# Inverse chunk sums as two half-precision parts in a four-engine attention pipeline

## The chip, the cores and the metric

The kernel runs on one core of a Trainium2 chip. Its engines work side by side, each on its own list of instructions in the order in which the code issues them, and wait for each other with semaphores: TensorE (PE; PEld is its weight load), VectorE (DVE), ScalarE (ACT), GpSimd (POOL) and SyncE (SP), which issues the DMAs. The metric is the device time of one execution in microseconds (us), the median of several runs.

## The reference

Two gated layers on x of shape 4 x 1024 x 128. Layer 0's attention, cut to what matters here (softmax is taken over each chunk of 64 keys, and the chunks are added up):

```python
xn = _layernorm(x, axis=-1)
h = _dynamic_conv(xn, w_kgen, b_kgen, w_conv, b_conv)
q = (h @ w_q.T)   # 16 heads of 64
k, v = h @ w_k.T, h @ w_v.T   # 4 heads of 64, each used by four query heads
kc = k.reshape(B, NH, C, SPLIT, HD)   # C = 16 chunks of SPLIT = 64 keys
scores = jnp.einsum('bhqd,bhckd->bhcqk', q, kc) * scale
w = jax.nn.softmax(scores.astype(jnp.float32), axis=-1)
chunk_out = jnp.einsum('bhcqk,bhckd->bhcqd', w, vc)
sum_w = w.sum(axis=-1, keepdims=True)
out = (chunk_out * sum_w).sum(axis=2) / (sum_w.sum(axis=2) + 1e-09)
...
x = x + (out @ w_o.T) * _silu(_L0_ffn_ref(xn, ...))
```

Layer 1 (causal attention, 16 experts with the best four mixed) follows and isn't touched.

## The kernel before, in words

Layer 0's attention is cut into 128 **slots** (`SLOTS`): one slot is one query head with one half (512) of the 1024 queries of one of the 4 batches. All 1024 keys are handled in 8 **units** `u` of 128 keys. Keys are permuted, so that a row within a unit belongs to a chunk.

For a slot h the work is spread over several turns of a loop that each engine runs by itself over h; the order within a turn is written out by hand, and an engine never goes out of its order. The names, with the line of their main instruction:

- `scores(h, t)` (L1326, L1327): TensorE computes small scores of 128 queries and all keys, two products side by side in the halves of the array. `maxima` (L877, VectorE) reduces them to one maximum per chunk. They are two slots ahead.
- `turn_maxima` (L1337, TensorE) turns the maxima round, `max_rows` (L588, ScalarE) copies them into rows of `q2`. One slot ahead.
- `turned_scores(h, u)` (L1349, L1350, TensorE): scores with keys on the partitions, two products into one of two banks; `exps(h, u)` (L596, ScalarE) takes the exponential into the slot's weights.
- `sum_units(h, u)` (L414, GpSimd): seven additions that sum a slot's eight units (`att_t`); each but the first waits for the one before. `q_rest` (L403, GpSimd) makes the second half-precision part of a later slot's queries, after `q_leading` (L577, L578, ScalarE).
- For the slot before: `sum_chunks` (L1362, TensorE) adds within chunks, in four column groups; `invert` (L885, VectorE) takes the reciprocal `zinv` of 128 x 128; `spread_inverse` (L1372, TensorE) spreads it from chunks to rows with four fp32 products into a bank; `normalize` (L891, VectorE) multiplies the weights by it, two units at a time, four times a slot (two of them a turn later).
- `quarter(h, q)` calls `products` (L1384, TensorE) for the weights with the values of a pair of slots, fp32, two products side by side in column halves; four such quarters a turn.
- Even turns hold the projection of queries for a later pair (L1312) with `whole_queries` (L567, L568, ScalarE) and `output` (L621, ScalarE). Odd turns hold the output projection (L1401) and, in 12 of 32, a shared key or value projection (L1296, L1301) with its copies. `add_gated` (L899, L902) adds to the residual once in 16 turns.

An addition of the slot's sum can't start before the exponential of its unit, the chunk sums not before the seventh addition, the spread not before the inverse, and the normalization not before the spread.

Of the kernel before, what the change touches and what calls it, by code (L numbers as in the profile page):

```python
# [18 lines left out]
def gated_layers(nc, x_in, w_q, w_k, w_v, w_o, w_kgen, b_kgen, w_conv, b_conv,  # L19
# [18 lines left out]
    F16_MAX = 65504.0  # L38

# [9 lines left out]
    with ctx:  # L49
# [29 lines left out]
        row_chunks = sb("row_chunks", [P, 4, P])  # L79
        zinv = sb("zinv", [P, P])  # L80
        att_t = [sb(f"att_t{i}", [P, 8, P]) for i in range(2)]
# [34 lines left out]
        def named(*names):  # L116
# [27 lines left out]
        st_psum, e_ready, sum_step, sum_ready, z_psum, zinv_ready, zb_psum, p_ready = named(  # L144
            "st_psum", "e_ready", "sum_step", "sum_ready", "z_psum", "zinv_ready", "zb_psum", "p_ready")
# [218 lines left out]
        def _(pool):  # L364
# [53 lines left out]
            for h in range(-4, SLOTS):  # L418
                if 0 <= h + 3 < SLOTS:
                    q_rest(h + 3)  # L420
                if h >= 0:
                    sum_units(h, 1)
# [60 lines left out]
        def _(act):  # L483
# [131 lines left out]

            def output(k):
# [169 lines left out]
        def _(dve):  # L786
# [133 lines left out]
            for i in range(2):  # L920
                nc.vector.tensor_reduce(chunk_rows[:, i * 16:(i + 1) * 16], ident[:].rearrange("p (c r) -> p c r", c=16), AX,
                                        ALU.add)
# [14 lines left out]
            for j in range(4):  # L937
                last = nc.vector.tensor_copy(row_chunks[:, j, :].rearrange("p (c r) -> p c r", c=16),
# [872 lines left out]
```

## Time and profile before

| | us |
|---|---|
| median of 3 runs (lowest, highest) | 2749.67 (2749.22, 2751.02) |
| the profiled execution | 2752.93 |
| its span in the trace | 2751.1 |
| TensorE busy | 2551.1 (93%) |
| VectorE busy | 2212.0 (80%) |
| ScalarE busy | 1801.9 (65%) |
| GpSimd busy | 1632.5 (59%) |

The slots of layer 0 run from about 150 to 1628 us; layer 1 takes the rest. A timeline row gives the start in us from the span's beginning, the busy time, the engine, the source line, the tiles written and read, the shape, and how many instructions were merged; in brackets the engine's idle time before and who ended it. Ends of matmuls are modelled and overlap the next one, so the distance of two starts (the pitch) tells what one costs. An fp32 product appears as two records.

### The profile page before, as it was taken

The page shows a single profiled execution, that of the slowest core. Times are in us where ns is not written, and L with a number is a line of the kernel's source. Part 1 is how long each engine was busy: PE and PEld are TensorE (multiplying, and loading weights), DVE is VectorE, ACT ScalarE, POOL GpSimd, SP SyncE. Part 2 cuts the span into 40 slices and gives each one's busy share as a digit, 9 for nine tenths or more (in the row PEclk, how much of TensorE's full clock was granted, in tenths as well). Part 3 has the DMA queues.
Part 4 walks back from the last instruction along what each step waited for, and adds up shares of the span by engine and source line. Part 5 has one row for each costly group of instructions (what it writes and reads, how often), then busy time and mean ns, then how long its engine had stood idle before and what let it go on. Part 6 is the DMA issues. An engine that isn't in the chain of part 4 may idle for free.

```text
span 2751.1 us, 46532 instructions
## 1 busy us (share of the span) xinstructions
PE 2551.1 (93%) x15572; PEld 1187.4 (43%) x15572; DVE 2212.0 (80%) x2559; ACT 1801.9 (65%) x3519; POOL 1632.5 (59%) x1411
## 2 busy tenths in 40 slices
PE   5989999999999999999999975999996889898987
PEld 3334444444344444344443434677771334343433
DVE  5378999898998989989889965788884777777775
ACT  4566666666666666666666634888884666656663
POOL 1088898888988889888888950000001554555455
PEclk9989999999999999999999985999996999999999
DMA  3000000000000000000000002000000000000000
GB/s 86 11 1 1 1 1 1 1 1 1 1 1 1 1 1 1 1 1 1 1 1 1 1 8 61 1 0 0 0 1 0 1 1 9 1 8 1 9 1 9
DMA packets 25879, 15.87 MB, mean 6 GB/s; under 512 B 8392, under 2 KB 23768, under 8 KB 25688
## 3 DMA queue, kind: packets, MB, share of 16 engines
q1 hardware_dynamic: 25688, 13.43, 1.9%
q8 instruction: 107, 1.75, 0.3%
q14 instruction: 84, 0.69, 0.1%
HBM read 11.33 MB, written 2.10 MB: 5 GB/s over the span
## 4 chain that ended last, share of the span: by engine, by line
PE 81%; DVE 8%; ACT 5%; issue 4%; POOL 1%; DMA 0%; SPq 0%; ACTq 0%; DVEq 0%; POOLq 0%
PE ps L1384 17%; PE ps L1349 8%; PE ps L1350 7%; PE ps L1326 6%; PE ps L1372 4%; PE ps L1647 4%; PE ps L1312 2%; PE ps L1539 2%; PE ps L1541 2%; PE ps L1540 2%; PE ps L1525 2%; PE ps L1527 2%; PE ps L1526 2%; PE ps L1401 2%; DVE negm L1107 2%
## 5 line engine op out<-in xcount | busy, mean ns | idle before, releaser
L414 POOL TENSOR_TENSOR att_t<-att_t,big 128x512 f32<-128x512 f32 x768 | 986.8, 1285 | 119.7 <-ACT big L596 10.2
L596 ACT ACTIVATE big<-ps 128x512 f32<-128x512 f32 x1024 | 556.3, 594 | 293.9 <-PE ps L1350 290.8
L877 DVE TENSOR_REDUCE negm<-ps 128x16 f32<-128x1024 f32 x512 | 617.8, 1207 | 37.5 <-PE ps L1327 36.3
L891 DVE TENSOR_TENSOR big<-big,ps 128x1024 f32<-128x1024 f32 x512 | 610.8, 1215 | 31.9 <-PE ps L1372 31.0
L1384 PE MATMUL ps<-big 128*64 128x512 f32 x2048 | 496.6, 606 | 1.4 <-DVE big L891 1.4
L1349 PE MATMUL ps<-qhi,kst 128*128 128x512 f16 x1024 | 392.7, 384 | 5.6 <-ACT big L596 4.8
L1350 PE MATMUL ps<-q,kst 128*128 128x512 f16 x1024 | 390.1, 381 | 0.0
L455 POOL TENSOR_TENSOR att_t<-att_t,big 128x512 f32<-128x512 f32 (+3 forms) x256 | 232.7, 935 | 168.7 <-ACT big L737 167.6
L737 ACT ACTIVATE big<-ps 128x512 f32<-128x512 f32 (+3 forms) x384 | 178.8, 490 | 171.1 <-PE ps L1634 100.2
L1107 DVE TENSOR_REDUCE negm<-ps 128x1 f32<-128x128 f32 (+7 forms) x256 | 189.7, 753 | 81.1 <-PE ps L1610 76.7
L437 POOL MEMSET wq_dup<- 128x64 f32 x1 | 0.2, 152 | 423.7 <-DVE big L1064 423.7
L403 POOL TENSOR_TENSOR q<-big,qhi 64x512 f16<-64x512 f32 x128 | 147.7, 1154 | 169.1 <-ACT qhi L578 168.6
L588 ACT ACTIVATE q<-ps 32x128 f16<-32x128 f32 x512 | 137.0, 268 | 156.2 <-PE ps L1337 151.7
L1384 PEld LDWEIGHTS ps<-big 128*64 128x64 f32 x2048 | 124.9, 136 | 208.3 <-issue 174.9
L1326 PE MATMUL ps<-kst,qhi 64*128 64x512 f16 x512 | 198.5, 388 | 11.7 <-DVE negm L877 11.7
L885 DVE RECIPROCAL zinv<-ps 128x128 f32<-128x128 f32 x128 | 122.6, 958 | 99.6 <-PE ps L1362 99.6
L1327 PE MATMUL ps<-big,qhi 64*128 64x512 f16 x512 | 198.5, 388 | 0.0
L1349 PEld LDWEIGHTS ps<-qhi,kst 128*128 128x128 f16 x1024 | 100.3, 98 | 216.6 <-issue 107.4
L1048 DVE TENSOR_TENSOR big<-big 128x1024 f16<-128x1024 f32 x128 | 155.9, 1218 | 30.3 <-ACT big L691 30.3
L1539 PE MATMUL ps<-vbd,big 128*128 128x128 f16 x1024 | 178.1, 219 | 2.0 <-DVE big L1048 2.0
L1541 PE MATMUL ps<-vbd,big 128*128 128x128 f16 x1024 | 178.1, 219 | 0.0
L1064 DVE SCALAR_TENSOR_TENSOR big<-ps,big 128x128 f32<-128x128 f32 (+1 forms) x512 | 146.3, 345 | 37.7 <-PE ps L1541 37.4
(233 smaller groups left out, 4774.7 us busy)
## 6 DMA issues: line engine op xcount, KB each, us to landing
x_sb<-in_L_attn_hidden_states SPq DMA_DIRECT2D x4, 512.0 KB, 5.2
big<-in_L_ffn_W SPq DMA_DIRECT2D x8, 256.0 KB, 3.1
big<-in_L_ffn_w SPq DMA_DIRECT2D x1, 2048.0 KB, 9.7
out_x<-x_sb SPq DMA_DIRECT2D x4, 512.0 KB, 3.3
big<-in_L_attn_Wqkv SPq DMA_DIRECT2D x1, 768.0 KB, 7.3
big<-in_L_attn_w_q SPq DMA_DIRECT2D x1, 512.0 KB, 5.6
big<-in_L_attn_w_o SPq DMA_DIRECT2D x1, 512.0 KB, 6.6
vcur<-in_positions SPq DMA_DIRECT2D x2, 256.0 KB, 3.9
```

Of the source, the lines that this page charges most:

```text
L414: last = nc.gpsimd.tensor_tensor(w, e[:, 0] if u == 1 else w, e[:, u], ALU.add)
L455: last = nc.gpsimd.tensor_tensor(total[:, c0:BANK], total[:, c0:BANK], unit[:, c0:BANK], ALU.add)
L596: nc.scalar.activation(weights_of(h)[:, u, :], ps[:, 2 + u % 2, :], ACT.Exp).then_inc(e_ready, 1)
L877: nc.vector.tensor_reduce(negm[h % 2][:, t, 0:16], s_ps.rearrange("p (u c r) -> p c u r", u=U, c=NCH), mybir.AxisListType.XY, ALU.max, neg ...
L891: nc.vector.tensor_tensor(e, e, ps[:, 5, :].unsqueeze(1).to_broadcast([P, 2, BANK]), ALU.mult).then_inc(p_ready, 1)
L1107: nc.vector.tensor_reduce(negm[t // HALF][:, t % HALF, 16 * m:16 * m + 1], src, AX, ALU.max, negate=True).then_inc(s1_max, 1)
L1326: nc.tensor.matmul(ps[:, 0, :], qhi[i][0:D, tile], kst[0:D, g, 0:BANK], start=True, stop=True)
L1349: nc.tensor.matmul(dst, kst[:, g, u * P:(u + 1) * P], qhi[i][:, cols], start=True, stop=False)
L1350: nc.tensor.matmul(dst, kst2[:, g, u * P:(u + 1) * P], q2[i][:, cols], start=False, stop=True).then_inc(st_psum, 1)
L1384: last = nc.tensor.matmul(ps[m * D:(m + 1) * D, 4, :], V[:, g, u, :], weights_of(2 * k + m)[:, u, :], start=(u == 0), stop=(u == U - 1))
L1539: nc.tensor.matmul(dst, hi, w_hi, start=(f == 0), stop=False)
L1541: last = nc.tensor.matmul(dst, lo, w_hi, start=False, stop=(f == F1 // P - 1))
```

## The change

The inverse `zinv` is no longer spread in fp32. ScalarE casts it to half precision (`leading_inverse` into `zinv_hi`), VectorE subtracts that from `zinv` (`rest_inverse` into `zinv_lo`, half precision), and `spread_inverse` adds two products of each quarter, with selectors in half precision. To keep within half precision's range `chunk_rows` and `row_chunks` are each scaled by 1/64 (`SPREAD`), once at the beginning. `spread_inverse` waits for the second part, the reciprocal for the part of the slot before, and both new operations for the spread of the slot before.

Besides, the four loops are written in another order. TensorE: the turned scores, before in four places (0 and 1, 2 and 3, 4 and 5, 6 and 7), stand in six (0; 1 and 2; 3 and 4; 5; 6; 7), the four product quarters in three places (0; 1 and 2; 3), the chunk sums ahead of quarters 1 and 2. ScalarE: as the diff shows. VectorE: the last normalization of the slot two back moved behind the reciprocal. GpSimd: the first addition stands ahead of the query rest. The calls of `fill` at the beginning keep their place (they do nothing from slot 0 on).

```diff
+    SPREAD = 64.0
...
-        row_chunks = sb("row_chunks", [P, 4, P])
+        row_chunks = sb("row_chunks", [P, 4, P], F16)
         zinv = sb("zinv", [P, P])
+        zinv_hi = sb("zinv_hi", [P, P], F16)
+        zinv_lo = sb("zinv_lo", [P, P], F16)
...
             for h in range(-4, SLOTS):
+                if h >= 0:
+                    sum_units(h, 1)
                 if 0 <= h + 3 < SLOTS:
                     q_rest(h + 3)
                 if h >= 0:
-                    sum_units(h, 1)
                     sum_units(h, 2)
...
+            def leading_inverse(h):
+
+                act.wait_ge(zinv_ready, h + 1)
+                if h:
+                    act.wait_ge(zb_psum, h)
+                nc.scalar.copy(zinv_hi[:], zinv[:]).then_inc(zhi_ready, 1)
+
...
                 here = 0 <= h < SLOTS
-                if 0 <= h + 1 < SLOTS:
-                    max_rows(h + 1)
-                if 0 <= h + 3 < SLOTS:
-                    q_leading(h + 3)
+                late = 0 <= h - 1 < SLOTS
...
-                fill(h, 0)
-                fill(h, 1)
                 if here:
                     exps(h, 0)
+                if 0 <= h + 1 < SLOTS:
+                    max_rows(h + 1)
+                if here:
                     exps(h, 1)
+                if 0 <= h + 3 < SLOTS:
+                    q_leading(h + 3)
+                if h < 0:
+                    fill(h, 0)
+                    fill(h, 1)
+                if here:
                     exps(h, 2)
+                if late:
+                    leading_inverse(h - 1)
+                if h % 2 == 0 and pair_left(h) is not None:
+                    output(pair_left(h))
+                if here:
                     exps(h, 3)
                     exps(h, 4)
                     exps(h, 5)
+                    exps(h, 6)
+                if pair_asked(h) is not None:
+                    whole_queries(pair_asked(h))
                 if shared_of(h) is not None:
                     copy_shared(h)
-                if h % 2 == 0 and pair_left(h) is not None:
-                    output(pair_left(h))
                 if here:
-                    exps(h, 6)
                     exps(h, 7)
-                if pair_asked(h) is not None:
-                    whole_queries(pair_asked(h))
-                fill(h, 2)
-                fill(h, 3)
+                if h < 0:
+                    fill(h, 2)
+                    fill(h, 3)
...
                 dve.wait_ge(z_psum, h + 1)
                 if h:
+                    dve.wait_ge(zlo_ready, h)
+                nc.vector.reciprocal(zinv[:], z_ps).then_inc(zinv_ready, 1)
+
+            def rest_inverse(h):
+
+                dve.wait_ge(zhi_ready, h + 1)
+                if h:
                     dve.wait_ge(zb_psum, h)
-                nc.vector.reciprocal(zinv[:], z_ps).then_inc(zinv_ready, 1)
+                nc.vector.tensor_tensor(zinv_lo[:], zinv[:], zinv_hi[:], ALU.subtract).then_inc(zlo_ready, 1)
...
+                do(nc.vector.tensor_reduce(chunk_rows[:, i * 16:(i + 1) * 16], ident[:].rearrange("p (c r) -> p c r", c=16), AX,
+                                           ALU.add))
+                do(nc.vector.tensor_scalar(chunk_rows[:, i * 16:(i + 1) * 16], chunk_rows[:, i * 16:(i + 1) * 16], 1.0 / SPREAD,
+                                           None, ALU.mult))
...
-                last = nc.vector.tensor_copy(row_chunks[:, j, :].rearrange("p (c r) -> p c r", c=16),
-                                             wide(ident[:, 32 * j:32 * j + 16], P // 16))
+                last = nc.vector.tensor_scalar(row_chunks[:, j, :].rearrange("p (c r) -> p c r", c=16),
+                                               wide(ident[:, 32 * j:32 * j + 16], P // 16), 1.0 / SPREAD, None, ALU.mult)
...
                     invert(h - 1)
+                if later:
+                    normalize(h - 2, 3)
+                if late:
+                    rest_inverse(h - 1)
                 if more:
                     maxima(h + 2, 2)
...
             def spread_inverse(h):
-                pe.wait_ge(zinv_ready, h + 1)
+                pe.wait_ge(zlo_ready, h + 1)
                 if h:
                     pe.wait_ge(p_ready, h * 4)
                 for j in range(4):
-                    last = nc.tensor.matmul(ps[:, 5, j * P:(j + 1) * P], row_chunks[:, j, :], zinv[:], start=True, stop=True)
+                    dst = ps[:, 5, j * P:(j + 1) * P]
+                    nc.tensor.matmul(dst, row_chunks[:, j, :], zinv_hi[:], start=True, stop=False)
+                    last = nc.tensor.matmul(dst, row_chunks[:, j, :], zinv_lo[:], start=False, stop=True)
                 last.then_inc(zb_psum, 1)
...
                 if here:
                     turned_scores(h, 0)
-                    turned_scores(h, 1)
                 if 0 <= h + 1 < SLOTS:
                     turn_maxima(h + 1)
+                quarter(h, 0)
                 if more:
                     scores(h + 2, 1)
-                fill(h, 0)
-                quarter(h, 0)
+                if h < 0:
+                    fill(h, 0)
+                if here:
+                    turned_scores(h, 1)
+                    turned_scores(h, 2)
+                if late:
+                    sum_chunks(h - 1)
...
                 quarter(h, 2)
-                if late:
-                    sum_chunks(h - 1)
```

TensorE, before, from `turn_maxima` of a turn to the spread of the inverse:

```order
L1337 MATMUL ps<-ident,negm 128x128
L1326 MATMUL ps<-kst,qhi 128x512
L1327 MATMUL ps<-big,qhi 128x512
L1384 MATMUL ps<-big 64x512 x6
L1362 MATMUL ps<-att_t,chunk_rows 32x128 x4
L1326 MATMUL ps<-kst,qhi 128x512
L1327 MATMUL ps<-big,qhi 128x512
L1349 MATMUL ps<-qhi,kst 128x512
L1350 MATMUL ps<-q,kst 128x512
L1349 MATMUL ps<-qhi,kst 128x512
L1350 MATMUL ps<-q,kst 128x512
L1372 MATMUL ps<-zinv,row_chunks 128x128 x4
```

The same engine after the change, again from `turn_maxima` (L1372 now; L1361 and L1362 are the small scores, L1384 and L1385 the turned ones, L1397 the chunk sums, L1421 the products, two rows for one quarter):

```order
L1372 MATMUL ps<-ident,negm 128x128
L1421 MATMUL ps<-big 64x512 x2
L1361 MATMUL ps<-kst,qhi 128x512
L1362 MATMUL ps<-big,qhi 128x512
L1384 MATMUL ps<-qhi,kst 128x512
L1385 MATMUL ps<-q,kst 128x512
L1384 MATMUL ps<-qhi,kst 128x512
L1385 MATMUL ps<-q,kst 128x512
L1397 MATMUL ps<-att_t,chunk_rows 32x128 x4
L1421 MATMUL ps<-big 64x512 x4
L1361 MATMUL ps<-kst,qhi 128x512
```

One quarter of products stands ahead of the small scores, turned scores 1 and 2 and the chunk sums follow, and two quarters come behind the chunk sums.

VectorE, before, one turn from its first maximum to its last operation for the slots (L877 maxima, L885 reciprocal, L891 normalization of two units):

```order
L877 TENSOR_REDUCE negm<-ps 128x16
L891 TENSOR_TENSOR big<-big,ps 128x1024 x2
L877 TENSOR_REDUCE negm<-ps 128x16
L885 RECIPROCAL zinv<-ps 128x128
L877 TENSOR_REDUCE negm<-ps 128x16
L891 TENSOR_TENSOR big<-big,ps 128x1024
L877 TENSOR_REDUCE negm<-ps 128x16
L891 TENSOR_TENSOR big<-big,ps 128x1024
```

VectorE after the change (L897 maxima, L905 reciprocal, L912 the new subtraction, L918 normalization), one turn likewise:

```order
L897 TENSOR_REDUCE negm<-ps 128x16
L918 TENSOR_TENSOR big<-big,ps 128x1024
L897 TENSOR_REDUCE negm<-ps 128x16
L905 RECIPROCAL zinv<-ps 128x128
L918 TENSOR_TENSOR big<-big,ps 128x1024
L912 TENSOR_TENSOR zinv_lo<-zinv,zinv_hi 128x128
L897 TENSOR_REDUCE negm<-ps 128x16
L918 TENSOR_TENSOR big<-big,ps 128x1024
L897 TENSOR_REDUCE negm<-ps 128x16
L918 TENSOR_TENSOR big<-big,ps 128x1024
```

The second of the two normalizations behind the first maximum moved behind the reciprocal, and the new subtraction follows it, ahead of the turn's third maximum.

## Rows read from the trace of the kernel before

**Rows 1.** Busy us (x instructions) by engine, granted clock, DMA share, GB/s: most slots.

```profile
200.00:1600.00 1400.00, 1394.17 (x7758) 581.77 (x7750) 1261.72 (x1135) 935.24 (x1942) 1223.16 (x968) 1.00 0.00 1
```

**Rows 2.** Timeline, TensorE, one slot: start us, us, what, count.

```profile
906.77 0.39 PE L1349 MATMUL ps<-qhi,kst 128*128 128x512 f16 x1
...
907.64 0.27 PE L1337 MATMUL ps<-ident,negm 128*128 128x128 f32 x1
...
908.17 2.79 PE L1384 MATMUL ps<-big 128*64 128x512 f32 x12
910.89 0.43 PE L1362 MATMUL ps<-att_t,chunk_rows 128*32 128x128 f32 x8
911.25 0.39 PE L1326 MATMUL ps<-kst,qhi 64*128 64x512 f16 x1
...
911.57 0.39 PE L1349 MATMUL ps<-qhi,kst 128*128 128x512 f16 x1
...
912.45 1.11 PE L1372 MATMUL ps<-zinv,row_chunks 128*128 128x128 f32 x8
913.39 0.38 PE L1349 MATMUL ps<-qhi,kst 128*128 128x512 f16 x1
...
914.35 0.39 PE L1326 MATMUL ps<-kst,qhi 64*128 64x512 f16 x1
...
916.91 1.08 PE L1384 MATMUL ps<-big 128*64 128x512 f32 x4
917.93 0.39 PE L1349 MATMUL ps<-qhi,kst 128*128 128x512 f16 x1
```

**Rows 3.** Timeline, GpSimd, the same slot: query rest and additions.

```profile
910.40 1.16 POOL L403 TENSOR_TENSOR q<-big,qhi 64x512 f16<-64x512 f32 x1 [0.82 <-ACT qhi L578]
911.58 1.27 POOL L414 TENSOR_TENSOR att_t<-big 128x512 f32<-128x512 f32 x1
912.99 8.38 POOL L414 TENSOR_TENSOR att_t<-att_t,big 128x512 f32<-128x512 f32 x6
```

**Rows 4.** Timeline, TensorE, half-precision products of 128 columns in layer 1.

```profile
1803.90 0.22 PE L1539 MATMUL ps<-vbd,big 128*128 128x128 f16 x1
...
1805.24 0.38 PE L1525 MATMUL ps<-kst,vbd 128*128 x1
```

**Rows 5.** Timeline, ScalarE, the slot of rows 2.

```profile
909.71 0.62 ACT L578 CAST qhi<-big 64x512 f16<-64x512 f32 x1
...
912.22 1.09 ACT L596 ACTIVATE big<-ps 128x512 f32<-128x512 f32 x2 [0.78 <-PE ps L1350]
```

**Rows 6.** Timelines, end of the slots: GpSimd's six additions, TensorE's chunk sums.

```profile
1615.93 8.37 POOL L414 TENSOR_TENSOR att_t<-att_t,big 128x512 f32<-128x512 f32 x6 [0.48 <-ACT big L596]
...
1624.35 0.42 PE L1362 MATMUL ps<-att_t,chunk_rows 128*32 128x128 f32 x8 [1.23 <-POOL att_t L414]
```

**Rows 7.** Timeline, VectorE, the slot of rows 2.

```profile
911.39 0.96 DVE L885 RECIPROCAL zinv<-ps 128x128 f32<-128x128 f32 x1 [0.33 <-PE ps L1362]
912.26 1.16 DVE L877 TENSOR_REDUCE negm<-ps 128x16 f32<-128x1024 f32 x1
...
918.19 2.34 DVE L891 TENSOR_TENSOR big<-big,ps 128x1024 f32<-128x1024 f32 x2
920.45 1.22 DVE L877 TENSOR_REDUCE negm<-ps 128x16 f32<-128x1024 f32 x1
```

**Rows 8.** One line (ns min/median/max), then timelines of VectorE and GpSimd, layer 1.

```profile
L902 DVE TENSOR_TENSOR x_sb<-x_sb,vbd x8: 691/693/1297, 369.4 to 1641.7; 128x512 f32<-128x512 f32 x8
...
2290.34 0.28 DVE L1107 TENSOR_REDUCE negm<-ps 128x1 f32<-128x128 f32 x1
2290.65 1.26 DVE L1097 TENSOR_TENSOR kst<-hcur_odd,kst 64x512 f16<-64x512 f32 x1
...
2290.64 0.72 POOL L455 TENSOR_TENSOR att_t<-att_t,big 128x256 f32<-128x256 f32 x1 [6.48 <-ACT big L737]
...
2291.33 0.91 POOL L455 TENSOR_TENSOR att_t<-att_t,big 128x128 f32<-128x128 f32 x1
```

More of the change, by code:

```diff
@@ L142, in gated_layers @@
         s_psum, s_max, mt_psum, mt_ready = named("s_psum", "s_max", "mt_psum", "mt_ready")
-        st_psum, e_ready, sum_step, sum_ready, z_psum, zinv_ready, zb_psum, p_ready = named(
-            "st_psum", "e_ready", "sum_step", "sum_ready", "z_psum", "zinv_ready", "zb_psum", "p_ready")
+        st_psum, e_ready, sum_step, sum_ready, z_psum, zinv_ready, zhi_ready, zlo_ready, zb_psum, p_ready = named(
+            "st_psum", "e_ready", "sum_step", "sum_ready", "z_psum", "zinv_ready", "zhi_ready", "zlo_ready", "zb_psum",
+            "p_ready")
         pv_psum, o_ready, y_psum, prod_ready, x_ready = named(
@@ L920, in _ @@
             for i in range(2):
-                nc.vector.tensor_reduce(chunk_rows[:, i * 16:(i + 1) * 16], ident[:].rearrange("p (c r) -> p c r", c=16), AX,
-                                        ALU.add)
+                do(nc.vector.tensor_reduce(chunk_rows[:, i * 16:(i + 1) * 16], ident[:].rearrange("p (c r) -> p c r", c=16), AX,
+                                           ALU.add))
+                do(nc.vector.tensor_scalar(chunk_rows[:, i * 16:(i + 1) * 16], chunk_rows[:, i * 16:(i + 1) * 16], 1.0 / SPREAD,
+                                           None, ALU.mult))
             variance(0, 0)
@@ L966, in _ @@
                     normalize(h - 2, 2)
-                    normalize(h - 2, 3)
                 if more:
                     maxima(h + 2, 1)
-                fill(h, 0)
+                if h < 0:
+                    fill(h, 0)
                 if late:
                     invert(h - 1)
+                if later:
+                    normalize(h - 2, 3)
+                if late:
+                    rest_inverse(h - 1)
                 if more:
                     maxima(h + 2, 2)
-                fill(h, 1)
+                if h < 0:
+                    fill(h, 1)
                 if late:
@@ L983, in _ @@
                     keys_rest(h)
-                fill(h, 2)
-                fill(h, 3)
+                if h < 0:
+                    fill(h, 2)
+                    fill(h, 3)
                 if h % 2 and pair_left(h) is not None and pair_left(h) % (NH // 2) == NH // 2 - 1:
@@ L1444, in _ @@
                     turned_scores(h, 0)
-                    turned_scores(h, 1)
                 if 0 <= h + 1 < SLOTS:
                     turn_maxima(h + 1)
+                quarter(h, 0)
                 if more:
                     scores(h + 2, 1)
-                fill(h, 0)
-                quarter(h, 0)
+                if h < 0:
+                    fill(h, 0)
+                if here:
[3 more added lines that the diff above has]
+                    sum_chunks(h - 1)
                 quarter(h, 1)
                 quarter(h, 2)
-                if late:
-                    sum_chunks(h - 1)
                 if more:
                     scores(h + 2, 2)
-                fill(h, 1)
+                if h < 0:
+                    fill(h, 1)
                 if here:
-                    turned_scores(h, 2)
                     turned_scores(h, 3)
+                    turned_scores(h, 4)
                 if late:
@@ L1464, in _ @@
                 if here:
-                    turned_scores(h, 4)
                     turned_scores(h, 5)
@@ L1468, in _ @@
                     scores(h + 2, 3)
+                if here:
+                    turned_scores(h, 6)
                 if shared_of(h) is not None:
@@ L1474, in _ @@
                     queries(h)
-                fill(h, 2)
-                if here:
-                    turned_scores(h, 6)
-                    turned_scores(h, 7)
+                if h < 0:
+                    fill(h, 2)
+                quarter(h, 3)
                 if 0 <= h + 3 < SLOTS:
                     scores(h + 3, 0)
-                fill(h, 3)
-                quarter(h, 3)
+                if here:
+                    turned_scores(h, 7)
+                if h < 0:
+                    fill(h, 3)
             for b in range(B):
```

## The prediction

> **What bounds the kernel now.** I read first the table of busy time by stretch. From 200 to 1600 us, inside the 128 slots of layer 0's attention, TensorE is busy 1394 of 1400 us at a granted clock of 1.00, VectorE 1262, GpSimd 1223, ScalarE 935 [rows 1]. TensorE sets the pace there, and two engines stand close behind. Then the timeline of one slot without shared work, engine by engine. TensorE: the slot that starts at 906.77 ends at 917.93, 11.16 us, with no idle time [rows 2]. The reader is to see the pitches, from start to start: two turned scores .87, or .88 behind the small scores; transposition and small scores together .53, small scores alone .32, so the transposition .21; three products 2.72 and one alone 1.02, so .85 for each further one and .17 for a run; chunk sums .36; the spread of the inverse .94. GpSimd: 1.18 from the query rest to the first addition, 1.41 to the next, 8.38 for six, and the query rest comes again: 10.97 of the 11.16 us [rows 3]. The six depend on each other, with some .15 between them.
>
> **The products of the inverse.** Four fp32 products (.94) become eight of 128 columns in half precision. Of that shape 24 stand between 1803.90 and 1805.24, .056 each, each with its own weights [rows 4]. Eight take .45: minus .49 a slot. The bound above is that the fp32 pitch stays (.94, no gain); I take .45, since shape and type are the same.
>
> **The order on TensorE.** The instructions use the array in four cuts: whole (turned scores, transposition, projections, spread), two row halves (small scores), two column halves (products), four column quarters (chunk sums). Leaving a cut has a price: two turned scores take .88 ahead of the spread and .96 ahead of small scores [rows 2], .08 to .10; a run of products costs .17 over its parts. Before, a slot has two runs of products and three exits from the whole cut; afterwards three runs (one, two and one products) and four exits. That gives back .17 + .10. The slot without waits is 11.16 - .49 + .27 = 10.94; the unrounded starts give a little less, and I take **10.9**, between 10.8 (no price for the fourth exit) and 11.0 (half-precision products dearer behind the new neighbours). TensorE's time alone thus promises .26 x 128 = 33 us, not .49 x 128 = 63.
>
> **The chain through GpSimd.** The chunk sums now stand 2.94 after the slot's start (.43 + .21 + 1.02 + .32 + .96); before it was 910.89 - 906.77 = 4.12. And the first addition of a slot needs the exponential of turned score 1, which moved from the head of the slot behind a product and the small scores, to 1.98. An exponential begins .65 behind its matmul (911.57 to 912.22), takes .60 (two take 1.09, overlapped), and GpSimd starts .07 behind ScalarE (909.71 + .62 to 910.40) [rows 2, 3, 5]. So the first addition starts at 1.98 + 1.32 = 3.30, the query rest at 4.60, the second addition at about 5.77, the last one ends 8.38 later, at 14.15, and the chunk sums can start .05 behind that (1615.93 + 8.37 to 1624.35) [rows 6]: 14.20. If the slot lasted 10.9, TensorE arrives at 10.9 + 2.94 = 13.84 and **waits about .35**; if it lasted over 11.3, it doesn't wait.
>
> **The new operations.** ScalarE's cast of the leading part waits for the reciprocal; behind it stand the copy of an output and exponential 3. The third exponential, ahead of it, comes behind two casts of .62, at 4.4; the new cast, at most .62 (64x512) [rows 5], is over by 5.6, and exponential 3 isn't possible before 5.49 + .65: hidden. Without that cover it would cost .6 a slot.
>
> On VectorE the reciprocal starts .49 behind the chunk sums (910.89 to 911.39), the next operation .87 behind it, and a normalization takes 1.13 [rows 2, 7]. So the subtraction for the second part is asked for 2.49 behind the chunk sums: at 5.43 in a slot without a wait. Its price: 512 columns take .69 and 1024 take 1.21, so 128 take about .30; a 128-column reduction took .28 [rows 7, 8]. VectorE has room for that. Behind it wait a maximum, with it the small scores, and TensorE's spread.
>
> But it reads two tiles of SBUF, and so does GpSimd nearly all the time. Such meetings are in the trace [rows 8]. A VectorE subtraction of 64x512 that began .01 after a GpSimd addition took 1.26 instead of .69: it ended at 2291.91, .55 after that addition (2290.64 + .72); the next addition, of only 128 columns, which had begun at 2291.33, lasted .91, until .32 after that subtraction. In layer 0 the addition to the residual, normally .693, once took 1.297. So one waits until the other's instruction is over, and whoever asked first comes next. The Trainium skill, page "SBUF — State Buffer", section "Who interferes with whom", states this as a rule: a VectorE instruction with two SBUF inputs and a GpSimd instruction that reads SBUF exclude each other for a whole instruction, and the second to issue blocks. The rows agree (1.26 against .69). Counting the .30 alone leads to the first rival below.
>
> So the phase decides. In a slot without a wait the subtraction asks at 5.43, during the query rest (4.60 to 5.76), comes next, works some .16 (the part of .30 that is left behind a wait, as .55 of .69), and holds the second addition up by about .07. The spread is due at 6.37 (2.94 + .36 + 1.87 + .32 + .88): no loss. That .07 makes the next slot's wait 14.27 - 13.84 = .43. There the subtraction asks at 5.43 + .43 = 5.86, while the second addition began at 5.77: it loses the race by about .1, gets in when that addition ends (7.05), and is done at 7.21. The spread starts .05 later, at 7.26 instead of 6.37: **.89**, the chain's .43 in it. The maximum behind the subtraction ends some 1.15 later, at 8.36; the small scores 3, due at 7.26 + .45 + .53 = 8.24, start some .2 late. This slot lasts 10.9 + .89 + .2 = 12.0, so the next one has no wait, and the game begins anew. Shared projections (odd slots) make the odd slot the long one anyway: odd slots lose, even ones pass.
>
> **The sum.** A pair of slots without shared work takes 10.9 + 12.0 = 22.9 against 2 x 11.16 = 22.3, .55 more; shared work adds the same on both sides. Some 62 of the 64 pairs run like this: plus 34. Outside the slots only a few small VectorE operations come in, early, whose results are wanted at the first slots: nothing. The profiled execution took 2752.93 (span 2751.1), 3.3 above the median of 2749.67; the sum gives 2787 for it, and 2749.67 + 34, rounded down, **2783** as median.
>
> **Rivals.** (1) The subtraction passes in odd slots too. It loses by about .1 only, and that hangs on the 10.9: at 11.0 the wait shrinks until it comes before the second addition. Then a pair lasts 2 x 10.9 + .43 = 22.2 instead of 22.3, minus 6 us, **2744**; with a slot of 11.0 it is 0, with a chain .2 shorter minus 18. For it: the margin is as small as some roundings. Against it: the pitches are read from rows that repeat in slot after slot. (2) Only TensorE counts: 21.8 a pair, minus 34 us, **2716**. For it: [rows 1] show TensorE alone without idle time. Against: GpSimd's 10.97 of 11.16 [rows 3], and its first addition now comes later and its sum is wanted earlier. (3) The subtraction loses in every slot: 24.0 a pair, plus 1.7 x 64 = 109, **2859**. It needs that an addition comes ahead of a VectorE instruction that asked before it; the row of 2291.33 speaks against it.
>
> **How the numbers follow.** Forecast .62, with its own range 2766 to 2796: a slot of 10.8 to 11.0 gives .2 a pair either way, 12 us. Rival 1 .27, rival 2 .05, rival 3 .04, others .02. The whole range, 2738 to 2796, leaves out rivals 2 and 3, the lower part of rival 1 and the edges, about .18. A change of .2% (5.5 us) is about what a measurement can tell from none. Faster: rival 2 and most of rival 1, .22; same: the rest of rival 1, .10; slower: the forecast, rival 3 and the others, .68.
>
> **What would show it.** Slots' starts in the timeline alternate between about 10.9 and 12.0 apart (those without shared work); the eight half-precision products take .45; TensorE waits at the chunk sums for GpSimd and at the spread for the subtraction, in odd slots alone; the subtraction lasts .3 to .6 in even slots and over 1 in odd ones. Wrong it is if the subtraction is short in nearly all slots (rival 1), if TensorE is as busy as before (rival 2), or if all lose (rival 3); the step most at risk is the race of 5.86 against 5.77.

## The result, and the profile after

The changed kernel takes **2841.64 us** (2838.62 to 2843.49, four runs) against 2750.35 for the kernel before on the same chip: a ratio of 1.0331 with a 95% interval of 1.0315 to 1.0347, 91 us slower. The forecast of 2783 had the direction; the time lies 46 us above the top of the range.

The table of busy time by stretch, 200 to 1600 us of the changed kernel, in the columns of [rows 1]:

```profile
200.00:1600.00 1400.00, 1300.27 (x7285) 473.52 (x7285) 1363.23 (x1181) 929.45 (x1944) 1138.73 (x909) 1.00 0.00 1
```

VectorE is now the engine with the most busy time: 1363 of 1400 us instead of 1262, while TensorE fell from 1394 to 1300. This busy time contains waiting: the 114 new subtractions in the stretch take 193.5 us, and at .28 each, as the last one shows below, they would take 32. The shares by engine of the chain that ended last, from the page of the changed kernel:

```profile
PE 56%; DVE 29%; issue 8%; ACT 5%; POOL 1%; DMA 0%; SPq 0%; ACTq 0%; DVEq 0%; POOLq 0%
```

In the kernel before, TensorE held 81% of that chain and VectorE 8%. Where VectorE's time goes, its timeline shows, two slots in a row (it answers to [rows 7]; in brackets idle time before):

```profile
930.75 1.16 DVE L918 TENSOR_TENSOR big<-big,ps 128x1024 f32<-128x1024 f32 x1
931.83 1.74 DVE L912 TENSOR_TENSOR zinv_lo<-zinv,zinv_hi 128x128 f16<-128x128 f32 x1
933.49 1.21 DVE L897 TENSOR_REDUCE negm<-ps 128x16 f32<-128x1024 f32 x1
...
941.68 0.96 DVE L905 RECIPROCAL zinv<-ps 128x128 f32<-128x128 f32 x1
942.55 1.16 DVE L918 TENSOR_TENSOR big<-big,ps 128x1024 f32<-128x1024 f32 x1
943.63 1.75 DVE L912 TENSOR_TENSOR zinv_lo<-zinv,zinv_hi 128x128 f16<-128x128 f32 x1
```

VectorE runs nearly without a pause from one slot to the next: from subtraction (L912) to subtraction 931.83 to 943.63, **11.80 us**. The subtraction alone holds it from 931.83 to 933.49. But VectorE doesn't set this pace alone. The critical chain through the same slot, each piece released by the one before (start, us, what):

```profile
931.91 1.66 DVE zinv_lo L912
933.57 1.14 DVE negm L897
...
934.76 0.39 PE ps L1361
...
941.26 0.40 PE ps L1397 x8
...
942.55 1.16 DVE big L918
943.71 1.67 DVE zinv_lo L912
```

It is a loop through two engines: the maximum stands behind the subtraction, the small scores (L1361) wait for that maximum, TensorE works on to the chunk sums (L1397), and VectorE's reciprocal, normalization and next subtraction follow. Once the loop is longer than TensorE's own work in a slot (10.82 us, below), whatever the subtraction waits more lengthens the slot. GpSimd in the second of these slots (answers to [rows 3]):

```profile
941.60 1.30 POOL L418 TENSOR_TENSOR att_t<-big 128x512 f32<-128x512 f32 x1 [1.10 <-ACT big L601]
942.85 1.15 POOL L407 TENSOR_TENSOR q<-big,qhi 64x512 f16<-64x512 f32 x1
943.97 1.26 POOL L418 TENSOR_TENSOR att_t<-att_t,big 128x512 f32<-128x512 f32 x1
```

The subtraction asks at 943.63, .37 before the query rest ends (942.85 + 1.15 = 944.00), and doesn't get in there. The second addition, which stands right behind, goes ahead at its normal 1.26, to 945.23; the subtraction ends at 945.38. So it is in nearly every slot: 119 of the 128 subtractions ask during a query rest, and each of the 119 ends only behind the addition that follows. The row of its source line (ns min/median/max):

```profile
L912 DVE TENSOR_TENSOR zinv_lo<-zinv,zinv_hi x128: 280/1748/2053, 147.0 to 1712.6; 128x128 f16<-128x128 f32 x128
```

110 of the 128 last over 1.6 us. The .28 is the last slot of all, when GpSimd had no work left. TensorE (answers to [rows 2]):

```profile
926.88 0.27 PE L1372 MATMUL ps<-ident,negm 128*128 128x128 f32 x1
...
933.63 0.23 PE L1408 MATMUL ps<-zinv_hi,row_chunks 128*128 128x128 f16 x1 [0.66 <-DVE zinv_lo L912]
933.69 0.22 PE L1409 MATMUL ps<-zinv_lo,row_chunks 128*128 128x128 f16 x1
...
934.03 0.22 PE L1409 MATMUL ps<-zinv_lo,row_chunks 128*128 128x128 f16 x1
934.08 0.38 PE L1384 MATMUL ps<-qhi,kst 128*128 128x512 f16 x1
...
938.25 0.38 PE L1384 MATMUL ps<-qhi,kst 128*128 128x512 f16 x1
...
938.68 0.27 PE L1372 MATMUL ps<-ident,negm 128*128 128x128 f32 x1
...
941.19 0.43 PE L1397 MATMUL ps<-att_t,chunk_rows 128*32 128x128 f32 x8
```

The eight half-precision products take .45, from 933.63 to 934.08; the .66 ahead of them is the wait for the subtraction. The waits by line, 200 to 1600 us (us in total, times, longest):

```profile
PEld ps L1408 <- DVE zinv_lo L912: 131.7, 113, 1.5
...
PE ps L1408 <- DVE zinv_lo L912: 76.2, 113, 1.0
...
PEld ps L1397 <- POOL att_t L418: 1.3, 3, 0.4
```

The predicted wait of TensorE for GpSimd at the chunk sums is all but absent (1.3 us). Transpositions (L1372) start 11.80 to 11.85 apart over slots without shared work (938.68 - 926.88 here), and 12.7 over those with a shared key; before, it was 11.16 to 11.19 and 12.05. So slots lost about .66 each against before, and 128 x .66 = 84 of the 91 us; none alternates. (That TensorE's wait is .66 too is chance: against a slot without the wait, 10.82 below, the loss is .98.) The rest stands in nine slots with the next batch's convolution, which lost 1.5 to 1.6: there two more VectorE instructions ask about 1.06 before the end of a GpSimd addition and wait for it, L878 with two SBUF inputs (2.14 us instead of 1.28) and L873 with one (1.61 instead of .81).

### The profile page after: what moved, and what is told of

It is laid out like the page before. It is cut to its first block, busy times and chain, and to the rows that moved or that the text cites. A ratio compares the mean times of both kernels' runs of the same rounds, so it can differ in the third digit from the quotient of the medians.

```text
span 2836.8 us, 47045 instructions
## 1 busy us (share of the span) xinstructions
PE 2537.4 (89%) x15572; PEld 1102.2 (39%) x15572; DVE 2408.0 (85%) x2689; ACT 1855.1 (65%) x3647; POOL 1622.3 (57%) x1411
## 3 DMA queue, kind: packets, MB, share of 16 engines
q8 instruction: 107, 1.75, 0.2%
## 4 chain that ended last, share of the span: by engine, by line
PE 56%; DVE 29%; issue 8%; ACT 5%; POOL 1%; DMA 0%; SPq 0%; ACTq 0%; DVEq 0%; POOLq 0%
DVE negm L897 8%; PE ps L1421 7%; DVE zinv_lo L912 7%; DVE big L918 6%; PE ps L1384 5%; PE ps L1385 4%; PE ps L1361 4%; PE ps L1690 3%; PE ps L1582 2%; PE ps L1584 2%; PE ps L1583 2%; PE ps L1568 2%; PE ps L1570 2%; PE ps L1569 2%; PE ps L1347 2%
## 5 line engine op out<-in xcount | busy, mean ns | idle before, releaser
L601 ACT ACTIVATE big<-ps 128x512 f32<-128x512 f32 x1024 | 583.6, 596 | 469.1 <-PE ps L1385 465.9
L897 DVE TENSOR_REDUCE negm<-ps 128x16 f32<-128x1024 f32 x512 | 621.9, 1215 | 30.9 <-PE ps L1362 29.1
L918 DVE TENSOR_TENSOR big<-big,ps 128x1024 f32<-128x1024 f32 x512 | 610.9, 1194 | 4.4 <-PE ps L1409 3.6
L1421 PE MATMUL ps<-big 128*64 128x512 f32 x2048 | 524.4, 612 | 2.2 <-DVE big L918 2.2
L1384 PE MATMUL ps<-qhi,kst 128*128 128x512 f16 x1024 | 395.4, 386 | 1.8 <-ACT big L601 1.0
L1385 PE MATMUL ps<-q,kst 128*128 128x512 f16 x1024 | 389.7, 381 | 0.0
L418 POOL TENSOR_TENSOR att_t<-big 128x512 f32<-128x512 f32 x128 | 165.7, 1294 | 156.0 <-ACT big L601 150.0
L1361 PE MATMUL ps<-kst,qhi 64*128 64x512 f16 x512 | 198.7, 388 | 28.5 <-DVE negm L897 18.2
L912 DVE TENSOR_TENSOR zinv_lo<-zinv,zinv_hi 128x128 f16<-128x128 f32 x128 | 213.9, 1671 | 0.4 <-ACT zinv_hi L626 0.4
L1361 PEld LDWEIGHTS ps<-kst,qhi 64*128 64x128 f16 x512 | 47.4, 92 | 400.7 <-issue 206.4
L1362 PE MATMUL ps<-big,qhi 64*128 64x512 f16 x512 | 198.7, 388 | 0.0
L1421 PEld LDWEIGHTS ps<-big 128*64 128x64 f32 x2048 | 113.4, 135 | 192.6 <-issue 184.4
```

The source lines that it names most:

```text
L418: last = nc.gpsimd.tensor_tensor(w, e[:, 0] if u == 1 else w, e[:, u], ALU.add)
L601: nc.scalar.activation(weights_of(h)[:, u, :], ps[:, 2 + u % 2, :], ACT.Exp).then_inc(e_ready, 1)
L897: nc.vector.tensor_reduce(negm[h % 2][:, t, 0:16], s_ps.rearrange("p (u c r) -> p c u r", u=U, c=NCH), mybir.AxisListType.XY, ALU.max, neg ...
L912: nc.vector.tensor_tensor(zinv_lo[:], zinv[:], zinv_hi[:], ALU.subtract).then_inc(zlo_ready, 1)
L918: nc.vector.tensor_tensor(e, e, ps[:, 5, :].unsqueeze(1).to_broadcast([P, 2, BANK]), ALU.mult).then_inc(p_ready, 1)
L1361: nc.tensor.matmul(ps[:, 0, :], qhi[i][0:D, tile], kst[0:D, g, 0:BANK], start=True, stop=True)
```

## The experiments

Theory 1: the subtraction, shut out by GpSimd, holds the slot up. Theory 2: the new orders make the slot long, and the wait only fills time that VectorE has. Each kernel is the changed one but for the edit shown.

**Without the subtraction.**

```diff
-                    rest_inverse(h - 1)
...
-                    last = nc.tensor.matmul(dst, row_chunks[:, j, :], zinv_lo[:], ...)
+                    last = nc.tensor.matmul(dst, row_chunks[:, j, :], zinv_none[:], ...)   # zeros
```

The spread and the next reciprocal wait for the cast instead.

> Left out: VectorE's subtraction; TensorE multiplies by a second part that is zero, so the eight products stay. Theory 1 (VectorE sets the pace, and 1.67 us of its 11.82 a slot are the subtraction, most of it waiting for GpSimd): VectorE is left with 10.15, so the next bound decides: GpSimd's chain, 11.3 a slot by the recorded working, .52 less than now in 128 slots, 2775 us; or TensorE alone, 10.9, 2724. Theory 2 (the new orders on TensorE make the slot long, and the subtraction's wait only fills time that VectorE has): 2840, no change.

Measured 2732.87 us, ratio to the kernel before .9936 (.9920 to .9953). Theory 2 is out. It is also less than the 2775 of GpSimd's chain in every slot: the slots beside one with a shared key take 10.82 us, and that one 12.09 instead of 12.05, so the chain delays only every other slot. The next two expectations charged that chain to every slot too, and their times came out lower as well.

**One input out of SBUF.**

```diff
-                nc.vector.reciprocal(zinv[:], z_ps).then_inc(zinv_ready, 1)
+                nc.vector.reciprocal(z_ps, z_ps).then_inc(zinv_ready, 1)
...
-                nc.scalar.copy(zinv_hi[:], zinv[:]).then_inc(zhi_ready, 1)
+                nc.scalar.copy(zinv_hi[:], z_ps).then_inc(zhi_ready, 1)
...
-                nc.vector.tensor_tensor(zinv_lo[:], zinv[:], zinv_hi[:], ALU.subtract)...
+                nc.vector.tensor_tensor(zinv_lo[:], z_ps, zinv_hi[:], ALU.subtract)...
```

The chunk sums' next writers on TensorE wait for the second part instead of the reciprocal.

> The reciprocal is written over the chunk sums in PSUM; cast and subtraction read it there, so the subtraction has one SBUF input instead of two. Nothing else changes. Theory 1 (two SBUF inputs shut out by GpSimd): the subtraction lasts .3 us instead of 1.7, the kernel is as fast as without a subtraction but for about .1 to .2 a slot: 2775 to 2795. Rival (what it waits for has nothing to do with where its inputs lie, for instance it waits for ScalarE's result or for a free output): 1.7 stays, 2840.

Measured **2730.99 us**, ratio .9928 (.9912 to .9945). The subtraction's source row:

```profile
L912 DVE TENSOR_TENSOR zinv_lo<-ps,zinv_hi x128: 269/277/293, 146.2 to 1604.6; 128x128 f16<-128x128 f32 x128
```

Never over .293 us, with GpSimd as busy as ever. The Trainium skill, page "SBUF — State Buffer", section "Who interferes with whom", says that a VectorE instruction with at most one SBUF input, outside the modes that use two ports, doesn't contend with GpSimd; the row agrees. The whole computation is in this kernel, and it is faster than both. So the second SBUF input costs 2841.6 - 2731.0 = 111 us, and everything else in the change gains 19. Its stretch from 200 to 1600 us, and three rows of TensorE:

```profile
200.00:1600.00 1400.00, 1371.30 (x7818) 515.91 (x7816) 1304.59 (x1261) 988.77 (x2077) 1226.08 (x977) 1.00 0.00 1
```

```profile
962.48 0.27 PE L1372 MATMUL ps<-ident,negm 128*128 128x128 f32 x1
...
973.30 0.27 PE L1372 MATMUL ps<-ident,negm 128*128 128x128 f32 x1
...
976.20 0.43 PE L1397 MATMUL ps<-att_t,chunk_rows 128*32 128x128 f32 x8 [0.32 <-POOL att_t L418]
```

A short slot takes 973.30 - 962.48 = 10.82. In the slot behind it, TensorE waits .32 at the chunk sums for GpSimd's last addition.

**Why the addition goes ahead.** The prediction let the subtraction in when the query rest ends. First, a wait that GpSimd doesn't need, so that the addition isn't there yet at that moment:

```diff
+                if u == 2:
+                    pool.wait_ge(q_ready, min(h + 4, SLOTS))
                 if u > 1:
                     pool.wait_ge(sum_step, ...)
```

> One wait more on GpSimd: the second addition of a slot waits until the query rest ahead of it has finished, though it doesn't need it, which puts the .145 us of a dependent pair between the two. Theory A (a VectorE instruction that waits gets in wherever GpSimd's next instruction is not yet there at the moment the running one ends): the subtraction lasts .35 to .5 instead of 1.75, VectorE loses 1.2 us of its slot, GpSimd's chain grows by .15; slots of about 11.4, 2790. Theory B (GpSimd's next goes ahead of a VectorE instruction of this kind in any case): subtraction 1.9, slots of 11.97, 2860.

Measured 2746.61 us, ratio .9985 (.9975 to .9994): one wait more on GpSimd saves 95 us. GpSimd's rows, then VectorE's:

```profile
1350.98 1.15 POOL L407 TENSOR_TENSOR q<-big,qhi 64x512 f16<-64x512 f32 x1
1352.27 2.69 POOL L420 TENSOR_TENSOR att_t<-att_t,big 128x512 f32<-128x512 f32 x2
```

```profile
1351.81 0.48 DVE L914 TENSOR_TENSOR zinv_lo<-zinv,zinv_hi 128x128 f16<-128x128 f32 x1
```

The addition begins .14 behind the query rest's end (1352.13), not .03 ahead of it, and the subtraction takes .48: .32 until the query rest is over, and .16 of work. All 68 subtractions that ask during a query rest get in at its end; another 49 ask in the gap itself and last .28. Theory A holds here. It leaves open why GpSimd's next came first without the gap, when in layer 1 it had not [rows 8]. So the query rest was moved, to stand behind the second addition:

```diff
-                if 0 <= h + 3 < SLOTS:
-                    q_rest(h + 3)
                 if h >= 0:
                     sum_units(h, 2)
+                if 0 <= h + 3 < SLOTS:
+                    q_rest(h + 3)
+                if h >= 0:
                     sum_units(h, 3)
```

> GpSimd's order is first addition, second addition, query rest, third addition. The subtraction then asks inside the second addition (128 partitions), with the query rest standing behind it without a dependency. Theory S (it is the query rest, on 64 partitions, that lets the next GpSimd instruction in ahead of a waiting VectorE; behind an instruction on 128 partitions whoever asked first comes next, as in layer 1): subtraction .5 to .8, slots of 11.2 to 11.4, 2765 to 2790. Theory B (GpSimd's next goes ahead in any case): subtraction 1.6 to 1.9, 2840 to 2860. If its asking shifts into another instruction, the row of the trace tells in which.

Measured 2753.83 us, ratio 1.0014 (1.0004 to 1.0024), 11 below the expected range, as short slots take 11.14; the subtraction's median is .744.

```profile
919.82 1.27 POOL L418 TENSOR_TENSOR att_t<-att_t,big 128x512 f32<-128x512 f32 x1 [0.39 <-ACT big L602]
921.05 1.21 POOL L407 TENSOR_TENSOR q<-big,qhi 64x512 f16<-64x512 f32 x1
922.21 1.27 POOL L418 TENSOR_TENSOR att_t<-att_t,big 128x512 f32<-128x512 f32 x1
```

```profile
920.50 0.73 DVE L913 TENSOR_TENSOR zinv_lo<-zinv,zinv_hi 128x128 f16<-128x128 f32 x1
```

It asks at 920.50, inside the second addition, gets in when that ends (921.09), and the query rest, already begun at 921.05, lasts 1.21 instead of 1.16. Without any gap, whoever asked first came next. Theory B is out: it is the query rest that lets its follower through. It differs from an addition in its 64 partitions, but also in its type and its tiles. The next three runs replace it by a GpSimd subtraction of the same types and columns, in the same place, into a scratch tile, on 128, 64 and 96 partitions:

```diff
-                nc.gpsimd.tensor_tensor(q2[i][0:D, cols], q_whole[0:D, h % 2], qhi[i][0:D, cols], ...
+                nc.gpsimd.tensor_tensor(scratch[0:n], weights_of(h - 3)[0:n, 0], qhi[i][0:n, cols], ...
```

> Left out: the second part of the queries (its place stays zero); in its stead GpSimd subtracts on all 128 partitions into a scratch tile, with the same types and columns and in the same place of its order. Everything else is the changed kernel. Theory S (it is the 64 partitions of the query rest that let the addition behind it in ahead of the waiting VectorE): the subtraction of the inverse lasts .4 to .6, 2740 to 2755. Rival (it is the kind of instruction, subtraction into half precision, or its place): 1.75 again, 2840 to 2855.

> Left out: the second part of the queries, as in the run with 128 partitions; the same GpSimd subtraction from the same tiles into the same scratch tile, but on partitions 0 to 63. Theory S (the number of partitions alone decides): the subtraction of the inverse lasts 1.75 again, slots of 11.82, 2835 to 2845. Rival (in the run with 128 partitions it was the other tile that it read, or its data): .4 to .6 as there, 2779.

> The same with 96 partitions: a quarter of the partitions is left idle by GpSimd's instruction. Theory S1 (any part of GpSimd that has nothing to do in an instruction goes on to the next): 1.75, 2835 to 2845. Theory S2 (only an idle upper half does it): .4 to .6 in every other slot, 2779.

Measured: 2779.31 us with 128 partitions (ratio 1.0103, 1.0083 to 1.0123), 2841.28 with 64 (1.0335, 1.0305 to 1.0365), 2839.82 with 96 (1.0330, 1.0300 to 1.0360). With 96, GpSimd's rows and the subtraction:

```profile
905.67 1.17 POOL L409 TENSOR_TENSOR scratch<-big,qhi 96x512 f16<-96x512 f32 x1
906.78 8.37 POOL L423 TENSOR_TENSOR att_t<-att_t,big 128x512 f32<-128x512 f32 x6
```

```profile
906.46 1.75 DVE L917 TENSOR_TENSOR zinv_lo<-zinv,zinv_hi 128x128 f16<-128x128 f32 x1
```

1.75 again, past the query rest's end (906.84) and the whole addition. With 128, GpSimd, VectorE and TensorE over two slots:

```profile
900.45 1.16 POOL L409 TENSOR_TENSOR scratch<-big,qhi 128x512 f16<-128x512 f32 x1
901.58 8.40 POOL L423 TENSOR_TENSOR att_t<-att_t,big 128x512 f32<-128x512 f32 x6
...
911.26 1.17 POOL L409 TENSOR_TENSOR scratch<-big,qhi 128x512 f16<-128x512 f32 x1
912.38 1.28 POOL L423 TENSOR_TENSOR att_t<-att_t,big 128x512 f32<-128x512 f32 x1
```

```profile
901.22 0.55 DVE L917 TENSOR_TENSOR zinv_lo<-zinv,zinv_hi 128x128 f16<-128x128 f32 x1
...
912.48 1.33 DVE L917 TENSOR_TENSOR zinv_lo<-zinv,zinv_hi 128x128 f16<-128x128 f32 x1
```

```profile
907.10 0.27 PE L1377 MATMUL ps<-ident,negm 128*128 128x128 f32 x1
...
910.03 0.43 PE L1402 MATMUL ps<-att_t,chunk_rows 128*32 128x128 f32 x8 [0.36 <-POOL att_t L423]
...
913.86 0.23 PE L1413 MATMUL ps<-zinv_hi,row_chunks 128*128 128x128 f16 x1 [0.25 <-DVE zinv_lo L917]
...
919.81 0.27 PE L1377 MATMUL ps<-ident,negm 128*128 128x128 f32 x1
```

At 901.22 the subtraction asks inside the 128-partition instruction and gets in at its end (901.61): .55. In the next slot TensorE waited .36 at the chunk sums (910.03), so the subtraction asks at 912.48, .10 behind the addition's start, loses, lasts 1.33, and TensorE waits at the spread (913.86). Slots of 10.82 and 12.71 alternate here (.89 of the longer one is a shared key's work), where the changed kernel has 11.80 and 12.71. Of the 72 subtractions that ask inside the 128-partition instruction, the 60 that ask .09 or more before its end get in at its end; the 12 that ask .06 or less before it lose. With 96 and 64 partitions all that ask inside it lose, 121 and 120, of which 111 each ask .09 or more before its end. So the number of partitions decides. This kernel alternates as was forecast. Its time is 24 above the range expected for it, which let the subtraction in in every slot. That its 2779 stands 4 us from the 2783 is in part luck: its pairs take .33 more than before, not .55, and the nine convolution slots add about 1.6 each.

Is it the width of VectorE's instruction? In layer 1 the ones that got in had 64 partitions.

```diff
+                nc.vector.tensor_tensor(zinv_lo[0:D], zinv[0:D], zinv_hi[0:D], ALU.subtract)...   # or D:P
```

> Left out: the subtraction on partitions 64 to 127, whose remainder stays zero; VectorE subtracts on partitions 0 to 63 alone, those on which GpSimd's query rest works. Everything else is the changed kernel. Theory E (the exclusion holds for the engines as a whole, and during a query rest GpSimd is already in the next addition with its other partitions): 1.75 us and slots of 11.82 as with 128 partitions, 2840. Theory H (it holds for each half of the partitions apart, or VectorE's width decides, since the instructions that got in ahead in layer 1 had 64 partitions): it gets in when the query rest ends, .4 to .6, 2740 to 2790.

> Left out: the subtraction on partitions 0 to 63; VectorE subtracts on partitions 64 to 127 alone, on which the query rest does nothing. Theory E: 1.75 us, 2840. Theory H: it meets either nothing during the query rest, .28 us and 2731 to 2750, or the addition that the upper half has begun early, in which case it lasts longer than on the lower half.

Measured 2831.54 (1.0300, 1.0270 to 1.0330) and 2854.48 us (1.0383, 1.0353 to 1.0413); the medians of the subtraction are 1.744 and 1.641. Both halves are passed over in every query rest (117 and 110 cases), so VectorE's width or half isn't what decides. The lower half's 10 us less than the changed kernel stand mostly in the nine convolution slots, where L878 and L873 don't wait (1.27 and .80). Why the upper half costs 13 us more than the full width, its rows suggest:

```profile
939.15 1.16 DVE L918 TENSOR_TENSOR big<-big,ps 128x1024 f32<-128x1024 f32 x1
940.34 1.65 DVE L912 TENSOR_TENSOR zinv_lo<-zinv,zinv_hi 64x128 f16<-64x128 f32 x1
942.02 1.23 DVE L897 TENSOR_REDUCE negm<-ps 128x16 f32<-128x1024 f32 x1
```

The instruction on partitions 64 to 127 starts only when the one before is over (939.15 + 1.16 = 940.31), and the next only when it is over itself (941.99). In the changed kernel and on the lower half neighbours overlap by .07 to .08 on either side. Short slots take 11.95 instead of 11.82.

**The parts alone.** The new orders with the four fp32 products, without cast and subtraction:

```diff
+                    last = nc.tensor.matmul(dst, row_chunks[:, j, :], zinv[:], start=True, stop=True)
```

> All new orders, but the inverse is multiplied as before, in four fp32 products; cast and subtraction are gone. Theory 1 (the new orders cost TensorE .15 a slot, the split gives .49 back): a slot without waits takes 10.82 + .49 = 11.31 against 11.16 before, and GpSimd's chain of 11.26 no longer binds; about .29 more a pair of slots, 64 pairs, 2768. Rival (the orders are better by themselves, and the split costs): 2735 to 2745.

Measured 2765.83 us, ratio 1.0055 (1.0038 to 1.0072): the orders cost 15, and with them the split, once its subtraction isn't shut out, gives 2765.8 - 2731.0 = 35 us back. A short slot takes 11.27. The reverse, the split (with the reciprocal in PSUM) in the orders of before:

```diff
                     invert(h - 1)
+                    rest_inverse(h - 1)
...
                     exps(h, 1)
+                    leading_inverse(h - 1)
                     exps(h, 2)
```

> The split alone, with the orders of before on every engine; the reciprocal stands in PSUM, so the subtraction isn't shut out. VectorE subtracts right behind the reciprocal, ScalarE casts ahead of exponential 2. Theory 1 (without new orders the spread is due too early): the reciprocal is over 5.48 after the slot's start, cast and subtraction with their hops take .65 to .7, so the spread starts at 6.2 instead of 5.68, and of the .49 that TensorE gains nothing is left: 2745 to 2755. Rival (TensorE's time counts): 11.16 - .49 = 10.67, below GpSimd's 10.97, so 10.97 to 11.05 a slot: 2727 to 2737.

Measured 2776.56 us, ratio 1.0092 (1.0075 to 1.0109), 22 above the top of theory 1. Short slots take 11.25, because TensorE waits in each:

```profile
902.07 0.23 PE L1397 MATMUL ps<-zinv_hi,row_chunks 128*128 128x128 f16 x1 [0.42 <-DVE zinv_lo L906]
```

The .42 eats most of the .49 that the products save; what makes the slot still .09 longer than before wasn't followed, nor were single long slots (12.6 to 14.9 us where 11.2 to 11.8 stood before); the longest hold an addition to the residual that lasts 1.75 instead of .69. Last, an attempt on the .32 that is left at the chunk sums, on top of the reciprocal in PSUM:

```diff
-                quarter(h, 0)
                 if more:
                     scores(h + 2, 1)
...
+                quarter(h, 0)
+                quarter(h, 1)
                 if late:
                     sum_chunks(h - 1)
-                quarter(h, 1)
                 quarter(h, 2)
```

On VectorE `normalize(h - 2, 3)` stands ahead of `invert(h - 1)`.

> The kernel with the reciprocal in PSUM, and on TensorE the products reordered: the first one behind turned score 2, the chunk sums behind the second one, so they come .85 later in the slot; as many runs of products as before the move. VectorE normalizes once more ahead of the reciprocal. Theory 1 (the chain of GpSimd's additions is what is waited for, .38 us at the chunk sums of every other slot, some 49 times): 2731 - 19 = 2712. Rival (the inverse now comes too late: the subtraction waits for the cast, then the spread for the subtraction, .3 to .5 a slot): 2731 to 2790.

Measured 2760.56 us, ratio 1.0038 (1.0024 to 1.0053). The wait at the chunk sums is gone, and another stands in its place:

```profile
908.51 0.39 PE L1361 MATMUL ps<-kst,qhi 64*128 64x512 f16 x1 [0.54 <-DVE negm L897]
```

The small scores, now 1.0 earlier in the slot, wait for VectorE's maximum. Short slots take 11.13 and more instead of 10.82. Both theories had missed that place.

| kernel | us | subtraction, median us |
|---|---|---|
| before | 2750 | none |
| changed | 2841.6 | 1.748 |
| no subtraction | 2732.9 | none |
| reciprocal in PSUM | 2731.0 | .277 |
| gap behind the query rest | 2746.6 | .280 |
| query rest behind two additions | 2753.8 | .744 |
| query rest replaced, 128 / 96 / 64 partitions | 2779.3 / 2839.8 / 2841.3 | 1.124 / 1.748 / 1.753 |
| subtraction on the lower / upper half | 2831.5 / 2854.5 | 1.744 / 1.641 |
| orders alone | 2765.8 | none |
| split in the old orders | 2776.6 | .291 |
| chunk sums later, reciprocal in PSUM | 2760.6 | .291 |

## Why the prediction was wrong in size

**The step that failed** is the rule "one waits until the other's instruction is over, and whoever asked first comes next", used for the even slots: "In a slot without a wait the subtraction asks at 5.43, during the query rest (4.60 to 5.76), comes next". It asked there (943.63 in a slot whose turned score 0 starts at 938.25: 5.38) and didn't come next: it lasted 1.75 instead of about .5, and the even slots take 11.80 to 11.85 instead of 10.9. The rule was read from a meeting of VectorE with GpSimd additions on 128 partitions [rows 8], and used for a GpSimd instruction on 64. The runs with 128, 96 and 64 partitions show that it holds for the first and not for the others. The Trainium skill, page "SBUF — State Buffer", section "Who interferes with whom", says that issue order decides who blocks; the row of 1.75 us differs, and the measurement decides.

**Rival 3**, the subtraction losing in every slot, was what happened. It was given .04 because "the row of 2291.33 speaks against it"; that row had the wrong width. Its 2859 was 17 too high. It took 12.0 for each slot, from 10.9, .89 at the spread and .2 at the small scores behind the maximum; measured they are 10.82, .83 and .15, together 11.80. That is 26 us less over 128 slots, and the convolution slots, which no term of the sum held, add some 8.

**Steps that the traces bear out.** In the changed kernel, counted from turned score 0 at 938.25: chunk sums at 2.94 (2.94 predicted), first addition 3.35 (3.30), query rest 4.60 (4.60), second addition 5.72 (5.77). The eight products take .45 (.45). The subtraction alone takes .28 (.30), and VectorE waited .4 us in all for the cast, so that is hidden. The slot without waits takes 10.82 (10.9), as the runs without the shut-out show. The wait at the chunk sums is .32 to .36 (.35) behind a short slot; in the changed kernel it is missing, as the prediction said for slots over 11.3. The race lost by .10 stands in the run with 128 partitions as it was worked out, .10 there too.

**Rival 1** (2744, it passes in every slot) is close to what the gap behind the query rest brought about, 2746.6, though by another way, the gap; without any waiting of the subtraction it was 2731.0. **Rival 2** (2716, only TensorE counts) was out even there, by GpSimd's chain.

## What to carry to other kernels

Before an instruction with two SBUF inputs is given to VectorE beside a busy GpSimd, look whether one of them can stay in PSUM: here that alone turned 3.3% slower into .7% faster. (One input outside SBUF isn't the whole rule: L873 has a single large SBUF input and waited too.) Where it can't, look at which GpSimd instruction it will meet: behind one that left partitions idle, an independent instruction on all 128 that followed without a gap went ahead of VectorE, and one needless wait between the two brought 95 us back. Busy time hides such waiting: 1.4 us a slot of VectorE's was waiting. A rule read from one meeting of two engines is safe only for meetings of the same width and order.

## What the runs showed of the hardware that was not expected

A VectorE instruction that has waited since the middle of a GpSimd instruction on 64 or 96 partitions is passed over by the next GpSimd instruction, on 128 (1.75 us instead of .28); behind one on 128 partitions it gets in first (.55), and the follower lasts about .05 longer. A follower as narrow as the one ahead of it wasn't tried. Why this is so is argued only: the Trainium skill, page "GPSIMD Engine Reference", section "2.1 Instruction dispatch", says that each of eight cores works on its own 16 partitions and starts the next instruction as soon as its share of the one before is done. By that, cores without work in one instruction would already be in the next when the others end. No row here shows GpSimd's cores apart, so the cause stays open. It would fit that 96 partitions act like 64, and that the half on which VectorE works doesn't matter.

VectorE's subtraction on partitions 64 to 127 doesn't overlap with its neighbours, which start at partition 0; the one on partitions 0 to 63 overlaps by .07 to .08 on each side. And a reciprocal written back into PSUM costs hardly more than one into SBUF: .97 against .96 us.
